# A masked two-layer transformer block on one core: key counts as weights instead of logarithms, late weights split in other places, block tables made later, expert results stored in pairs

**Trace summary.** One profiled execution on the slowest core, in us unless ns is written; L12 is line 12 of the kernel. 1 busy time (PEld: TensorE's weight loads), 2 busy tenths in 40 slices (PEclk: granted clock), 3 DMA queues, 4 the chain that ended last, 5 costly groups with the idle time before them and its releaser, 6 DMA issues.

```text
span 549.3 us, 7944 instructions
## 1 busy us (share of the span) xinstructions
PE 492.6 (90%) x2639; PEld 343.3 (62%) x2639; DVE 382.4 (70%) x779; ACT 255.1 (46%) x481; POOL 139.1 (25%) x142
## 2 busy tenths in 40 slices
PE   3897869999999999989979999999999968988983
PEld 1454445555555555435758888888888847876862
DVE  4877958987977888754757568737854867331697
ACT  4203457567775757673536262535434415552000
POOL 4002436325253321200241103401410050004740
PEclk9899798999999999999879999999999979999798
DMA  7100011079930000000352010101100024763342
GB/s 256 61 2 1 0 38 40 1 264 322 338 110 1 1 0 2 0 1 1 108 134 76 0 41 11 67 1 38 48 30 19 21 77 139 220 200 97 108 144 79
DMA packets 23808, 42.55 MB, mean 77 GB/s; under 512 B 8146, under 2 KB 18514, under 8 KB 23506
## 3 DMA queue, kind: packets, MB, share of 16 engines
q1 hardware_dynamic: 21458, 35.68, 20.2%
q0 software_dynamic: 2304, 6.29, 3.6%
HBM read 32.65 MB, written 21.89 MB: 99 GB/s over the span
## 4 chain that ended last, share of the span: by engine, by line
PE 37%; DVE 8%; DMA 2%; issue 2%; ACT 1%; SPq 1%; POOL 1%; DVEq 0%; ACTq 0%; POOLq 0%
PE psG L1628 5%; PE psG L1629 5%; PE psG L1630 5%; PE psS L1628 4%; PE psS L1630 4%; PE psS L1629 4%; DMA expert_results<-block_out 2%; DVE y L2074 1%; DVE y L2071 1%; PE psO L1628 1%; DVE attT L1874 1%; PE psO L1630 1%; PE psO L1629 1%; PE psM L1628 1%; PE psM L1630 1%
## 5 line engine op out<-in xcount | busy, mean ns | idle before, releaser
L677 ACT ACTIVATE Pr<-psS 128x512 f32<-128x512 f32 x128 | 71.7, 603 | 52.1 <-PE psS L544 26.5
L758 DVE TENSOR_REDUCE few_Qa<-psG 128x2 fp32r<-128x512 f32 x116 | 74.7, 685 | 28.6 <-PE psG L526 28.4
L765 DVE SCALAR_TENSOR_TENSOR Pr<-Pr,few_W 128x1024 f32<-128x1024 f32 x48 | 65.7, 1369 | 7.5 <-ACT Pr L677 7.5
L524 PE MATMUL psG<-few_KG,QG 128*128 128x512 f32 x116 | 55.2, 518 | 3.5 <-DVE few_Qa L758 3.5
L544 PE MATMUL psS<-few_QAT,few_KP 128*128 128x512 f32 x128 | 51.5, 458 | 3.3 <-ACT Pr L677 2.0
L1861 DVE CAST hT_hi<-V 128x512 fp32r<-128x512 f32 x64 | 31.4, 490 | 27.0 <-ACT V L1800 15.3
L1863 DVE TENSOR_TENSOR hT_lo<-V,hT_hi 128x512 fp32r<-128x512 f32 x64 | 46.7, 730 | 2.2
L526 PE MATMUL psG<-Mneg,few_identb 128*128 128x512 bf16 x116 | 46.7, 403 | 0.0
L544 PEld LDWEIGHTS psS<-few_QAT,few_KP 128*128 128x128 f32 x128 | 22.2, 192 | 27.8 <-issue 23.6
L1837 POOL DMA_INDIRECT expert_rows<-crow,place_in x24 | 23.7, 989 | 57.7 <-DVE place_in L2012 45.1
L396 POOL TENSOR_TENSOR few_Qa<-Qn,few_Qa 128x256 fp32r<-128x256 f32 x16 | 18.5, 1159 | 63.9 <-ACT few_Qa L628 59.1
(11 more groups left out here) (325 smaller groups left out, 1260.5 us busy)
## 6 DMA issues: line engine op xcount, KB each, us to landing
expert_rows<-zeros_dram SPq DMA_DIRECT2D x8, 1536.0 KB, 23.8
block_rows<-expert_rows SPq DMA_DIRECT2D x31, 128.0 KB, 2.7
expert_results<-block_out SPq DMA_DIRECT2D x31, 128.0 KB, 2.6
Pr<-xT_dram SPq DMA_DIRECT2D x2, 1024.0 KB, 9.2
staged<-w_dram SPq DMA_DIRECT2D x4, 512.0 KB, 3.0
x1T<-xT_dram SPq DMA_DIRECT2D x4, 512.0 KB, 4.1
staged<-ew_dram SPq DMA_DIRECT2D x4, 512.0 KB, 3.7
out_dram<-attT SPq DMA_DIRECT2D x12, 128.0 KB, 1.8
```

What stands on the lines that cost most here:

```text
L524: nc.tensor.matmul(o, QG[:, (u // 2) % 2, st * P:st * P + P], self.KG[:, u % 2, 2 * p:2 * p + 2, :], start=True, stop=False)
L677: nc.scalar.activation(Pr[:, i % JOBS, 512 * f:512 * f + 512], psS[:, f, :], ACT.Exp, scale=SCALE).then_inc(self.s["s_exp"], 1)
L758: nc.vector.tensor_reduce(self.Qa[:, f % SLOTS, st, 2 * p:2 * p + 2, 48], self.guard_bank(i)[0][:, p, :].rearrange("p (h t) -> p h t", h=2 ...
L765: nc.vector.scalar_tensor_tensor(pr, pr, FMAX, self.W[:, r, :], ALU.min, ALU.mult).then_inc(self.s["s_prob"], 1)
```

**Old kernel.**

| | us |
|---|---|
| median of 3 runs (549.67 to 551.88) | 551.54 |
| the profiled execution | 551.14 |
| its span in the trace | 549.3 |
| busy: PE / DVE / ACT / POOL | 492.6 / 382.4 / 255.1 / 139.1 |

**Task.**

```
s_scores = einsum('bhsd,bhskd->bhsk', Q, K[:, :, idx]) * scale      # 32 listed keys for each query
sparse   = einsum('bhsk,bhskd->bhsd', softmax(s_scores), V[:, :, idx])
x = x + (relu((out @ Wo.T + bo) @ w1 + b1) @ w2 + b2)               # Wo, w1, w2: the first layer's weights
h = gelu(x @ fc1.T + b)                                             # fc1, fc2, experts: the second layer's
c = concat(h @ fc2.T, h @ experts[indices].T)
logits = c @ router.T;  p = softmax(logits);  top 2 of 8 experts
x = x + sum over the two (c @ expert_weights[e] + p_e) * w_e
```

**Patch.**

- No job is logged: all 64 have a weigh step on VectorE, and none has the four extra matmuls. The logarithm's steps and tiles (`LH`, `LL`, `ident32`) go.
- `KG` is made by ScalarE: four activations (Copy with a mask column as scale, 128 x 256) a unit, in place of one GpSimd instruction.
- The late pieces are split one by one at jobs of chunks 0, 1 and 2; all low parts by VectorE. SP's loads of later pieces move to the same places. `Wc` has two names, so that chunks 2 and 3 alone wait for the second WcB. `attention_hi` of the next chunk now stands ahead of the splits at y.
- The block tables are made by a function `find_blocks`, with the same instructions, behind the splits of both halves of y.
- Block results are stored in pairs: three pairs of places, 16 stores in place of 31. The rings for block rows go from 8 to 6, the loads ahead from 6 to 5.

```diff
-BLOCK_AHEAD, LOAD_AHEAD, ROW_RING, SPLIT_RING, OUT_RING, REGS = 3, 6, 8, 4, 4, 8
+BLOCK_AHEAD, LOAD_AHEAD, ROW_RING, SPLIT_RING, OUT_PAIRS, REGS = 3, 5, 6, 4, 3, 8
-LOGGED = (3, 7)
...
-                    if 1 <= n <= n_jobs and (n - 1) % JOBS not in LOGGED:
+                    if 1 <= n <= n_jobs:
                         yield "weigh", n - 1
...
-                    if what == "guard_keys":
-                        pool.wait_ge(self.s["kt_out"], i // 2 + 1)
...
-                        nc.gpsimd.tensor_tensor(
-                            self.KG[:, i % 2, :, :],
...
-                    if what == "logs":
-                        pool.wait_ge(self.s["log_hi"], 1)
-                        nc.gpsimd.tensor_tensor(self.LL[:, :, :], self.logs, self.LH[:, :, :].bitcast(F32),
-                                                ALU.subtract).then_inc(self.s["log_lo"], 1)
...
-                                                  self.QAT[:, u % 2, j // 2, q], start=True, stop=not logged)
-                            if logged:
-                                nc.tensor.matmul(psS[:, f, :], self.ident32[:, :], self.LL[:, r, q], start=False, stop=False)
-                                mm = nc.tensor.matmul(psS[:, f, :], self.ident32[:, :], self.LH[:, r, q], start=False, stop=True)
+                                                  self.QAT[:, u % 2, j // 2, q], start=True, stop=True)
...
-                    if what == "logs":
-                        act.wait_ge(self.s["atleast1"], 1)
-                        nc.scalar.activation(self.logs, self.marks, ACT.Ln).then_inc(self.s["ln_out"], 1)
-                        act.wait_ge(self.s["log_ready"], 1)
-                        nc.scalar.copy(self.LH[:, :, :], self.logs).then_inc(self.s["log_hi"], 1)
...
+                    if what == "guard_keys":
+                        act.wait_ge(self.s["kt_out"], i // 2 + 1)
+                        if i >= 2:
+                            act.wait_ge(self.s["g_scores"], 2 * JOBS * (i - 1))
+                        for h in range(HG):
+                            mm = nc.scalar.activation(self.KG[:, i % 2, h, :], self.KT[:, :], ACT.Copy,
+                                                      scale=headmask[:, HG * (i % 2) + h:HG * (i % 2) + h + 1])
+                        mm.then_inc(self.s["kg_ready"], 1)
...
-        LATE_AT = (("h", 2), ("h", 3), ("h", 5), ("h", 6), ("y", 0), ("y", 0), ("gelu", 1), ("gelu", 4), ("c", 0))
+        LATE_AT = (("y", 0, 0), ("y", 0, 0), ("y", 0, 1), ("gelu", 0, 4), ("c", 0, 0), ("c", 0, 1), ("c", 1, 0), ("c", 1, 1),
+                   ("c", 2, 0))
...
-                    split_lo(nc.vector, dve, [k for k in late_at(stage, c, i) if k % 2])
+                    split_lo(nc.vector, dve, late_at(stage, c, i))
...
+                    if c == SORTED:
+                        yield "blocks", c, 0, "", 0
...
-                    if i >= OUT_RING:
-                        act.wait_ge(out_sem[i % OUT_RING], 16 * (i // OUT_RING))
-                    nc.scalar.copy(block_out[:, i % OUT_RING, :], ps[:, 0:D]).then_inc(d["a_out"], 1)
+                    pair = i // 2
+                    if pair >= OUT_PAIRS and i % 2 == 0:
+                        act.wait_ge(out_sem[pair % OUT_PAIRS], 16 * (pair // OUT_PAIRS))
+                    nc.scalar.copy(block_out[:, pair % OUT_PAIRS, i % 2, :], ps[:, 0:D]).then_inc(d["a_out"], 1)
...
-            load_pieces(sp, LATE[2:], eid)
...
+                load_pieces(sp, [k + 2 for k in late_at(stage, c, i) if k + 2 < len(pieces)], eid)
...
-                if stage == "sorted":
+                if stage == "sorted" and (i % 2 or i == BLOCKS - 1):
                     sp.wait_ge(d["a_out"], n + 1)
-                    sp.dma_start(made[i * P:i * P + P, :], block_out[:, i % OUT_RING, :]).then_inc(out_sem[i % OUT_RING], 16)
+                    pair, m = i // 2, i % 2 + 1
+                    sp.dma_start(made[2 * pair * P:(2 * pair + m) * P, :].rearrange("(b p) e -> p b e", p=P),
+                                 block_out[:, pair % OUT_PAIRS, 0:m, :]).then_inc(out_sem[pair % OUT_PAIRS], 16)
```

More of the change, by code:

```diff
@@ L74 @@
 ADD_AFTER = (1, 2, 4, 5, 7)
-LOGGED = (3, 7)
-def weighed_before(n):
-    full, rest = divmod(n, JOBS)
-    return full * (JOBS - len(LOGGED)) + sum(j not in LOGGED for j in range(rest))
 class Shape:
@@ L1563, in bass_adaln_ffn @@
         rows_sem = [sem(f"block_in{i}") for i in range(ROW_RING)]
-        out_sem = [sem(f"block_stored{i}") for i in range(OUT_RING)]
+        out_sem = [sem(f"block_stored{i}") for i in range(OUT_PAIRS)]
         back_sem = [sem(f"back{i}") for i in range(TT_)]
@@ L1654, in dense_tensor @@
             for stage, c, i, e, n in part:
-                if stage == "mix":
+                if stage in ("mix", "blocks"):
                     continue
@@ L1823, in dense_pool @@
             pool.wait_ge(s["attention_done"], 1)
-            split_lo(nc.gpsimd, pool, [i for i, at in zip(LATE, LATE_AT) if i % 2 == 0 and at[0] in ("h", "y")])
             attention_lo(pool, 1)
-            split_lo(nc.gpsimd, pool, [i for i, at in zip(LATE, LATE_AT) if i % 2 == 0 and at[0] in ("gelu", "c")])
             for c in range(SORTED):
@@ L1840, in dense_pool @@
             pool.wait_ge(d["placed_out"], 1)
-            for i in range(OUT_RING):
-                pool.wait_ge(out_sem[i], 16 * len(range(i, BLOCKS, OUT_RING)))
+            for i in range(OUT_PAIRS):
+                pool.wait_ge(out_sem[i], 16 * len(range(i, (BLOCKS + 1) // 2, OUT_PAIRS)))
             for i in range(SORTED * TT):
@@ L1863, in split, with find_blocks @@
                 nc.vector.tensor_tensor(tile.lo[at], v, tile.hi[at].bitcast(F32), ALU.subtract).then_inc(d["parts"], 1)
+            def find_blocks():
+                dve.wait_ge(d["at_lo"], SORTED + 1)
+                link(nc.vector.tensor_tensor(rows_of, held[:, SORTED * TT, :], held[:, 0, :], ALU.subtract))
+                settle()
+                link(nc.vector.tensor_tensor(over, rows_of[:, :, None].to_broadcast([P, NE, ROOM // P]),
+                                             full_blocks[:, None, :].to_broadcast([P, NE, ROOM // P]), ALU.is_gt))
+                settle()
+                link(nc.vector.tensor_reduce(blocks_of, over, AX.X, ALU.add))
+                settle()
+                below = scratch[:, 0:NE * NE].rearrange("p (e f) -> p e f", f=NE)
+                link(nc.vector.tensor_tensor(below, earlier_expert, blocks_of[:, None, :].to_broadcast([P, NE, NE]),
+                                             ALU.mult))
+                settle()
+                link(nc.vector.tensor_reduce(blocks_before, below, AX.X, ALU.add))
+                settle()
+                link(nc.vector.tensor_tensor(blocks_to, blocks_before, blocks_of, ALU.add))
+                settle()
+                link(nc.vector.tensor_tensor(past, blocks_to[:, None, :].to_broadcast([P, BLOCKS, NE]),
+                                             block_no[:, :, None].to_broadcast([P, BLOCKS, NE]), ALU.is_le))
+                settle()
+                link(nc.vector.tensor_reduce(expert_of, past, AX.X, ALU.add))
+                passed = scratch[:, 0:BLOCKS * NE].rearrange("p (s e) -> p s e", e=NE)
+                link(nc.vector.tensor_tensor(passed, past, blocks_of[:, None, :].to_broadcast([P, BLOCKS, NE]), ALU.mult))
+                settle()
+                link(nc.vector.tensor_reduce(before_of, passed, AX.X, ALU.add))
+                link(nc.vector.tensor_scalar(expert_at[:, 0:BLOCKS], expert_of, float(NE - 1), float(D), ALU.min, ALU.mult))
+                link(nc.vector.tensor_scalar(first_row, expert_of, float(NE - 1), float(ROOM), ALU.min, ALU.mult))
+                settle()
+                link(nc.vector.tensor_tensor(left, block_no, before_of, ALU.subtract))
+                settle()
+                link(nc.vector.scalar_tensor_tensor(before_of, left, float(P), first_row, ALU.mult, ALU.add))
+                settle()
+                nc.vector.tensor_scalar(row_at[:, 0:BLOCKS], before_of, float(NE * ROOM - P), None,
+                                        ALU.min).then_inc(d["blocks_known"], 1)
+                link(nc.vector.scalar_tensor_tensor(moved, blocks_before, float(P), held[:, 0, :], ALU.mult, ALU.subtract))
+                settle()
+                every = SORTED * 2 * TT
+                shifted = scratch[:, 0:every * NE].rearrange("p (a e) -> p a e", e=NE)
+                link(nc.vector.tensor_tensor(shifted, chosen.rearrange("p c k t e -> p (c k t) e"),
+                                             moved[:, None, :].to_broadcast([P, every, NE]), ALU.mult))
+                settle()
+                link(nc.vector.tensor_reduce(first_row[:, 0:every], shifted, AX.X, ALU.add))
+                settle()
+                nc.vector.tensor_tensor(place_out.rearrange("p c k t -> p (c k t)"), place.rearrange("p c k t -> p (c k t)"),
+                                        first_row[:, 0:every], ALU.add).then_inc(d["placed_out"], 1)
```

(3 more changed lines are left out.)

93 lines of the change are left out of this document (11 added, 82 removed).

**Outcome.** Faster: a run takes 2.7% less time than it did.

The changed kernel takes **535.43 us** (median of 10 runs, 534.53 to 537.20) against 550.16 before, ratio 0.9731 (95% interval 0.9703 to 0.9758): 14.8 us less. The forecast was 526.5, in a range of 518 to 538. The sign, the late weights and the block tables came as worked out; the attention did not, and its miss is most of the 9 us between.

The account below looks back on a forecast made before the run. TensorE was taken to bound the kernel, with VectorE close behind and the attention's floor after the change. Terms -2.9, -1.3, -6, -2.8, -6.3, -2.8, -2.5 sum to -24.6, so 551.14 becomes 526.5 us, range 518 to 538.

Parts of the forecast that it names:

- Late weights: Chunk 0: with pieces moved behind h, TensorE's 3.68 us wait and the slow-clock matmuls behind it go, -6.3.
- Tables: Before chunk 3's gelu: with tables behind y's splits, TensorE's 5.06 us wait falls to 2.3, half clock as before, -2.8.
- Table load: Ahead of the first exponential: the second activation table load, 1.28 us, leaves the path, -1.3.
- Opening with it: Start to first exponential: Mneg ends 1.45 earlier, TensorE's 1.42 us wait goes, -2.9, plus -1.3 for the table load.
- Steady stretch and end of the attention: Attention: -6 in the steady stretch with VectorE the floor, -2.8 at the end from 12 fewer matmuls.
- I leave two of them, 3.8: Steady stretch: of 10.1 us winnable at best, two longest waits of 1.9 remain, giving -6.
- -3.8, when `KG` goes to ScalarE: Steady stretch, VectorE: three weigh steps slowed beside GpSimd's KG return to normal length, -3.8 of VectorE's time.
- Pair stores: Blocks: half the stores nearly end ScalarE's 10.0 us of waits; TensorE's idle 3.2 us is the ceiling, -2.5.
- VectorE's pace in full: Rival for the attention: VectorE sets the whole period, steady stretch gives 0 to +2; 533, at most 535; chance 0.17.
- The clock in the attention: Rival: short TensorE waits drop the attention's clock to 1.2 GHz; a third of the stretch gives 563; chance 0.05.
- TensorE as the bound: Rival: waits swallow all weigh steps (-11.4) and two slow-clock stretches go, 517.8; chance 0.13.
- signs named ahead: Attention guard waits about 10, clock 1.00; no early table load; chunk 0 waits under 1; 2.3 before gelu; blocks 30 to 31.

Follow-up runs that it names:

- nolog: The kernel before with only the logarithms taken out, KG still made by GpSimd: 543.32 us, ratio 0.986.
- pad: The changed kernel with the logarithm's unused tiles set aside again, so the first layer's weights lie at their old addresses: 531.82 us, ratio 0.9687.
- cut: The changed kernel with GpSimd's long subtractions in the attention each cut into eight: 530.82 us, ratio 0.9646.
- spread: The changed kernel with a unit's four KG activations put at four successive jobs instead of one piece: 529.56 us, ratio 0.9627.
- best_pad: The changed kernel with KG activations spread, first unit's KG by GpSimd, long subtractions cut into eight, unused tiles set aside: 521.41 us, ratio 0.9478.
- late: The kernel before with only the late weights split at the new places and attention_hi ahead of the splits at y: 544.30 us, ratio 0.9891.
- pairs: The kernel before with only the block results stored in pairs (rings 6, loads 5 ahead): 549.99 us, ratio 0.9991.
- tables: The kernel before with only the block tables moved behind the splits of y's second half: 546.24 us, ratio 0.9929.

**Why the prediction was right and where it was wrong.**

**The sum over parts held, the size of one term did not.** The attention part alone gives -4.6, the late weights -6.0, the tables -3.9, the stores -0.5: -15.0 together, against -14.8 for all. As far as their intervals tell, the parts hardly act on each other. That 535.4 lies in the range is owed to the range's width on the steady term, and not to that term.

- *Late weights*, -6.3 forecast, -6.0 alone and -6.3 in the profile: right, mechanism and size. No low part of a weight releases TensorE anywhere.
- *Tables*, -2.8 forecast: right in the trace (5.06 to 2.16 us). Whether the clock falls behind it varied between the two profiles, so the profile of a single execution carries some 1 to 1.5 us of chance here.
- *Table load*: right; the only load ahead of gelu's is at 0.74 us. *Opening with it*: -4.2 forecast, -3.3 found. The four activations took 1.70 us, as reckoned (1.64), but `W` came 2.0 later and `Mneg` 2.7 later than in `nolog`: it ended at 59.76, where the forecast had 58.87, and that 0.9 is the miss.
- *Steady stretch and end of the attention*, -8.8 forecast, -1.3 found: **the step that failed.** Between the 4th and the 104th of the 128 exponentials (84.10 to 224.19 before) the changed kernel reads:

```profile
81.40:220.35 138.95, 126.51 (x682) 64.59 (x682) 130.15 (x168) 101.31 (x218) 39.18 (x59) 1.00 0.31 107
```

  Both floors came as reckoned, TensorE's 126.51 against 125.2 and VectorE's 130.15 against 129.7, and the clock was 1.00; but the stretch fell by 1.1 us (from 140.09), not by 6. The sentence that failed is the one on the waits, "I leave two of them, 3.8": VectorE still waits 8.5 us here for guards, while TensorE, which makes them, now waits 12.6 itself (2.1 before), 6.6 for ScalarE and 6.0 for VectorE.

  Two more sentences fell short. "ScalarE ... was busy 94.76 of 139.80, so it can": a share of busy time was used for a burst. At a unit's turn ScalarE has QG, KT, a weight and `KG` in one piece, and exponentials stand behind them; spread, this gave 5.7 us. "-3.8, when `KG` goes to ScalarE": these collisions went, but with a third more weigh steps those with GpSimd's other work grew from 3.1 to 8.3; the mean in the earlier trace rows held 7 us of collisions, of which the forecast looked at `KG`'s alone. Cut, GpSimd's subtractions gave back 4.7. The end of the attention lost some 1.3 us to the clock. And a cost that no row of the trace before could show was put at nothing: the weights' new address, 2.4 in `pad`, most of it in the chunks.
- *Pair stores*, -2.5 forecast, -0.5 (interval +0.9 to -1.9) found: the step "TensorE's idle time of 3.2 us is the ceiling" took ScalarE's wait and TensorE's gap for one thing. In the changed kernel some three quarters of the gaps (3.2 of 4.3 us) are at the reading of registers.
- *The rivals.* VectorE's pace in full (533 to 535) is the time that came, by luck, as the mechanism holds only in part: `cut`, which shortens VectorE's work, won 4.7, but VectorE was idle 17.7 us of the attention, and `spread`, which moves only ScalarE's, won 5.7. The clock in the attention stayed up (0.99, as before). TensorE as the bound is nearly the state that `best_pad` reached.

Of the signs named ahead, four came true: VectorE's waits (8.5 us in the stretch above, 12.2 in the whole attention), the table load, chunk 0 without a wait, 2.16 us before chunk 3's gelu. The first did not bring the gain that it was to show. The blocks' sign came half true, as ScalarE's waits for stores went and the time did not come: 32.3 us from their first matmul to their last against 33.0, where 30 to 31 was forecast. The sign of failure, TensorE's waits for `Qa` over 5 us, was just missed (4.7), while its waits for `Pr`, 5.3, were the ones to name.

One profile of the attention is good to some 4 us: with the same instructions it took 170.5 us before, 172.4 in `late` and 174.0 in `pairs`. Most of this is the granted clock: from the start of the seventh unit's exponentials to the last one's it was 1.00 before and 0.90 in `late` and `pairs`, and the stretch took 32.4 us against 35.4. The last unit in the changed kernel and in `pad`, which run the same instructions there:

```profile
231.60:244.48 12.88, 11.06 (x51) 4.06 (x54) 10.13 (x11) 9.74 (x20) 0.00 (x0) 0.87 0.00 0
230.93:242.49 11.56, 9.73 (x51) 3.83 (x54) 9.97 (x11) 9.74 (x20) 0.00 (x0) 1.00 0.00 0
```

What stays open is why the clock falls there in one execution and not in another. The gains of the experiments above are therefore those of the timed rounds, not of single profiles.

**What to carry to other kernels.**

Before a step is moved to an engine that is "half idle", look at what stands behind it *at the moment it is issued*; four short instructions between other work cost little where one piece of 1.7 us kept TensorE waiting at the turns, up to 1.4 us. Taking one partner away from a contended port takes its collisions, but those with the others can grow; making the long partner short took them all below 0.4 us. A wait of an engine in front of TensorE is worth its length only if TensorE's own gaps stand at the same places.

**What the runs showed of the hardware that was not expected.**

- The same matmuls start 0.232 or 0.237 us apart on the mean depending on where their weights lie in SBUF; 16.9 KB of unused tiles ahead of them made the difference (`pad`, 2.4 us).
- The granted clock is partly chance. From the last turn of `An` to `y` in chunk 0, `before` took 11.74 us with matmuls 0.43 apart at the start of `h`'s rest, `pairs` 10.13, with the same instructions up to there; a wait of 2.2 us ahead of chunk 3's gelu was followed by the half clock in `tables` and by the full clock in the changed kernel.
- A VectorE instruction with two SBUF inputs that starts beside GpSimd's 2.38 us subtraction waits for its end; eight subtractions of an eighth leave it at most 1.54 us where it had up to 3.18.
- Reading seven or eight numbers from SBUF into TensorE's registers leaves a gap of 0.7 to 1.4 us (none at block 8 in `before` and `pairs`), reading 15 one of 2.3, reading three or four none or 0.4 to 0.7.
